# Ten of twelve heads turned on VectorE in pairs, three shared banks, and new orders of work

## The diff under test

VectorE turns ten heads instead of eight, two heads with one instruction (five of 128x1024 where there were eight of 128x512); TensorE transposes two heads instead of four. The bank of these transposes is given up: there are three misc banks, and the transposes take turns in two of them with the other uses. The step that finds the shares of the heads (the reciprocals of the sums, zero for empty rows) is cut in two. A transfer of moved blocks is 10 heads wide instead of 8. The first layer's value weights are staged in `blocks` and not in `probT`. The orders on all five queues are new; the orders before stand in the listing above, and only the new ones are shown here.

```diff
...
-MOVED = 8
+MOVED = 10
...
+PAIR = 2
...
-MISC = {"rows": (0, 1), "qk": (0, 1, 0), "out": (1, 1), "v": (0, 1)}
+MISC = {"rows": (0, 2), "qk": (2, 0, 1), "out": (2, 1), "v": (2, 0), "turn": (0, 1)}
...
-        probT_bank = psum("probT_bank")
...
-        misc_bank = [psum(f"misc_bank{i}") for i in range(2)]
+        misc_bank = [psum(f"misc_bank{i}") for i in range(3)]
...
-                   probT[:, :, :, :].rearrange("p a b c -> p (a b c)")[:, 0:CH * H],
+                   blocks[:, :, :].rearrange("p a b -> p (a b)")[:, 0:CH * H],
...
-                sync.wait_ge(heads_ready, u.before(1).count(PARTS, 1))
-                sync.wait_ge(blocks_done, u.count(MOVED, MOVED))
+                sync.wait_ge(heads_ready, u.before(1).count(PARTS, PARTS))
+                sync.wait_ge(blocks_done, u.count(MOVED // PAIR, MOVED // PAIR))
...
             def slot(unit):
                 for stage, role, i in (
+                    (write_share, output, 0), (store, late, 0), (spread_share, output, 0), (move_blocks, attend, 2),
+                    (move_blocks, attend, 0), (move_blocks, attend, 1), (move_blocks, attend, 3),
...
             def slot(unit):
                 for stage, role, i in (
+                    (add_half, attend, 2), (add_half, attend, 3), (add_rest, attend, 0), (add_half, attend, 4),
+                    (add_half, attend, 5), (add_half, attend, 6), (add_half, attend, 7),
+                    (add_output_bias, attend, 0), (add_rest, attend, 1), (add_half, attend, 8),
+                    (add_half, attend, 9), (heads_low, output, 0), (add_half, attend, 10), (add_half, attend, 11),
+                    (heads_low, output, 1), (invert_deviation, norm, 0), (add_rest, attend, 2),
+                    (add_half, project, 0), (add_half, project, 1),
...
-                    act.wait_ge(blocks_done, before.count(MOVED, of + 1))
+                    act.wait_ge(blocks_done, before.count(MOVED // PAIR, of // PAIR + 1))
...
             def copy_probT(u, step):
...
-                if u.k == 0 and n == 0:
-                    act.wait_ge(vo_low_done, 2)
...
-                                     probT_bank[:, :], ACT.Copy).then_inc(act_copy_done, 1)
+                                     misc_bank[MISC["turn"][n]][:, :], ACT.Copy).then_inc(act_copy_done, 1)
             def normalise(u, i):
...
             def slot(unit):
                 for stage, role, i in (
+                    (normalise, project, 1), (exps, attend, 0), (rows_high, project, 0), (rows_high, project, 1),
+                    (exps, attend, 1), (exps, attend, 2), (exps, attend, 3), (copy_probT, output, 10),
+                    (exps, attend, 4), (exps, attend, 5), (copy_probT, output, 11), (exps, attend, 6),
+                    (load_rows, norm, 0), (exps, attend, 7), (exps, attend, 8), (exps, attend, 9),
+                    (load_bias, project, 0), (copy_qk, project, 0), (heads_high, output, 0), (copy_qk, project, 1),
+                    (exps, attend, 10), (heads_high, output, 1), (exps, attend, 11), (copy_qk, project, 2),
+                    (normalise, norm, 0),
...
-            def turn_blocks(u, step):
-                if step == 0:
+            def turn_blocks(u, pair):
+                if u.k == 0 and pair == 0:
+                    dve.wait_ge(vo_low_done, 2)
+                if pair == 0:
...
-                dve.wait_ge(exp_done, u.count(2 * HEADS, 2 * step + 2))
-                n = TILES * TILES * HEAD
-                nc.vector.transpose(blocks[:, :, step * n:(step + 1) * n].rearrange("p a (b i) -> p b a i", i=HEAD),
-                                    prob[:, (u.k * HEADS + step) % PROB, :, :].rearrange("p q (k a i) -> p (q k) a i", k=TILES, a=QUADS)
+                dve.wait_ge(exp_done, u.count(2 * HEADS, 4 * pair + 4))
+                n = PAIR * TILES * TILES * HEAD
+                at = (u.k * HEADS + PAIR * pair) % PROB
+                nc.vector.transpose(blocks[:, :, pair * n:(pair + 1) * n].rearrange("p a (b i) -> p b a i", i=HEAD),
+                                    prob[:, at:at + PAIR, :, :].rearrange("p h q (k a i) -> p (h q k) a i", k=TILES, a=QUADS)
...
             def find_share(u, _):
...
+            def make_share(u, _):
...
             def slot(unit):
                 for stage, role, i in (
+                    (mean, project, 0), (mean, project, 1), (add_value_bias, attend, 0), (add_value_bias, attend, 1),
+                    (negate_scores, attend, 0), (negate_scores, attend, 1), (negate_scores, attend, 2),
+                    (negate_scores, attend, 3), (result, late, 0), (rows_low, project, 0), (find_share, output, 0),
+                    (result, late, 1), (rows_low, project, 1), (make_share, output, 0), (turn_share, output, 0),
+                    (negate_scores, attend, 4), (negate_scores, attend, 5), (negate_scores, attend, 6),
+                    (negate_scores, attend, 7), (turn_blocks, attend, 0), (turn_blocks, attend, 1),
+                    (negate_scores, attend, 8), (turn_blocks, attend, 2), (scale_heads, output, 0),
+                    (negate_scores, attend, 9), (turn_blocks, attend, 3), (turn_blocks, attend, 4),
+                    (scale_heads, output, 1), (negate_scores, attend, 10), (negate_scores, attend, 11),
+                    (statistics, norm, 0), (statistics, norm, 1),
...
             def transposes(u, step):
...
-                pe.wait_ge(act_copy_done, u.count(TURNED, n))
...
-                        mm = nc.tensor.transpose(probT_bank[:, k * N + q * P:k * N + (q + 1) * P],
+                        mm = nc.tensor.transpose(misc_bank[MISC["turn"][n]][:, k * N + q * P:k * N + (q + 1) * P],
...
-                    project_v: ("v", values_done, TILES), project_out: ("out", result_done, TILES)}
-            last_use = [None, None]
-            def use_bank(stage, u, i, wait=True):
+                    project_v: ("v", values_done, TILES), project_out: ("out", result_done, TILES),
+                    transposes: ("turn", act_copy_done, TURNED)}
+            last_use = [None, None, None]
+            def use_bank(stage, u, i):
+                if stage is transposes:
+                    i -= MOVED
...
-                if wait and last_use[bank] is not None:
+                if last_use[bank] is not None:
...
             def slot(unit):
                 for stage, role, i in (
+                    (project_keys, attend, 1), (weigh_values, late, 1), (project_keys, attend, 2),
+                    (project_v, attend, 0), (project_v, attend, 1), (scores, attend, 0), (project_out, late, 0),
+                    (transpose_rows, project, 0), (project_out, late, 1), (transpose_rows, project, 1),
+                    (scores, attend, 1), (transposes, output, 10), (transposes, output, 11),
+                    (project_queries, project, 0), (project_keys, project, 0), (project_queries, project, 1),
+                    (scores, attend, 2), (weigh_values, output, 0), (project_queries, project, 2),
...
```

More of the change, by code:

```diff
@@ L270, in slot @@
                 for stage, role, i in (
-                    (spread_share, norm, 0), (move_blocks, ahead, 1), (move_blocks, ahead, 0),
-                    (move_blocks, ahead, 2), (move_blocks, ahead, 3), (store, norm, 0), (write_share, ahead, 0),
+                    (write_share, output, 0), (store, late, 0), (spread_share, output, 0), (move_blocks, attend, 2),
+                    (move_blocks, attend, 0), (move_blocks, attend, 1), (move_blocks, attend, 3),
                 ):
```

## What the kernel has to compute

```python
def gnn(x, bias, Wq, Wk, Wv, bv, Wo, bo):          # x: (32, 256, 384)
    q = (x @ Wq.T).reshape(b, n, 12, 32)
    k = (x @ Wk.T).reshape(b, n, 12, 32)
    v = (x @ Wv.T + bv).reshape(b, n, 12, 32)
    scores = jnp.einsum('bqhd,bkhd->bhqk', q, k) * 384 ** -0.5 + bias[:, None]
    row_nonzero = jnp.any(scores != 0, axis=-1, keepdims=True)
    p = jnp.nan_to_num(jax.nn.softmax(jnp.where(row_nonzero, scores, -jnp.inf), axis=-1))
    return jnp.einsum('bhqk,bkhd->bqhd', p, v).reshape(b, n, 384) @ Wo.T + bo

h = jnp.maximum(_layernorm(x), 0.0)
x = x + gnn(h, adj + adj, ...)                     # layer 0
h = jnp.maximum(_layernorm(x), 0.0)
x = x + gnn(h, adj, ...)                           # layer 1
```

## Baseline

| | |
|---|---|
| Median of three runs | 1541.04 us (1540.31 to 1543.13) |
| Profiled execution, own time | 1543.57 us |
| Profiled execution, span | 1541.8 us |
| TensorE matmul busy | 1461.1 us, 95% |
| VectorE busy | 1294.2 us, 84% |
| GpSimd busy | 1278.9 us, 83% |
| ScalarE busy | 1220.1 us, 79% |
| Mean granted TensorE clock | 0.988 |

### Its profile

How to read it: one execution, slowest core, us unless ns; L and a number is a source line. 1 busy time by engine, 2 the same in 40 slices (tenths; PEclk the granted TensorE clock), 3 DMA queues, 4 the chain that set the end, 5 groups by cost and what they waited for, 6 DMA issues and landing times.

```text
span 1541.8 us, 43365 instructions
## 1 busy us (share of the span) xinstructions
PE 1461.1 (95%) x13312; PEld 1200.3 (78%) x13312; DVE 1294.2 (84%) x4614; ACT 1220.1 (79%) x3913; POOL 1278.9 (83%) x1674
## 2 busy tenths in 40 slices
PE   6999999999999999999999999999999999999985
PEld 5787787877887877887887877887887887888764
DVE  6788898888898888898898888888888888888882
ACT  6778878878887887887887788788788788788772
POOL 4888888888888888888888888888888888888883
PEclk9999999999999999999999999999999999999996
DMA  5544545645545545545545545546455555455453
GB/s 188 138 108 121 146 122 135 145 120 134 138 117 140 138 121 143 133 120 142 136 122 144 124 123 141 136 126 148 119 129 138 133 130 138 117 144 135 96 127 93
DMA packets 116391, 202.36 MB, mean 131 GB/s; under 512 B 30656, under 2 KB 83392, under 8 KB 116160
## 3 DMA queue, kind: packets, MB, share of 16 engines
q1 hardware_dynamic: 99840, 179.92, 47.8%
q10 hardware_dynamic: 16320, 19.66, 4.2%
HBM read 51.64 MB, written 13.63 MB: 42 GB/s over the span
## 4 chain that ended last, share of the span: by engine, by line
PE 66%; SPq 12%; DVE 11%; DMA 5%; issue 4%; ACT 2%; POOL 0%; DVEq 0%; POOLq 0%; ACTq 0%
PE misc_bank L700 21%; SPq L230 11%; PE misc_bank L731 11%; PE misc_bank L719 10%; PE score_bank L637 10%; PE values_bank L659 9%; DMA moved<-blocks 4%; DVE neg L530 4%; PE probT_bank L649 3%; DVE blocks L542 3%; ACT prob L410 2%; DVE values L514 2%; PE misc_bank L680 2%; DVE largest L550 1%; DVE rowsT_low L505 1%
## 5 line engine op out<-in xcount | busy, mean ns | idle before, releaser
L410 ACT ACTIVATE prob<-neg,guard 128x256 f32<-128x256 f32 x1536 | 762.6, 502 | 112.5 <-DVE guard L530 106.1
L530 DVE CUSTOM_DVE_ANT_0 neg<-score_bank,bias 128x256 f32<-128x256 f32 x1536 | 554.6, 416 | 46.0 <-PE score_bank L637 42.7
L315 POOL TENSOR_TENSOR half<-neg 128x256 f32<-128x256 f32 x768 | 546.6, 737 | 54.2 <-DVE guard L530 49.0
L542 DVE STREAM_TRANSPOSE blocks<-prob 128x512 f32<-128x512 f32 x512 | 327.0, 678 | 8.5 <-ACT prob L410 8.0
L410 ACT ACTIVATION_READ_ACCUMULATOR prob<-neg,guard 128x1 f32 x1536 | 295.2, 192 | 0.0
L322 POOL TENSOR_TENSOR half<-half 128x512 f32<-128x512 f32 x192 | 246.7, 1285 | 28.1 <-POOL half L315 0.9
L332 POOL TENSOR_TENSOR headsT_low<-headsT,headsT_high 128x512 fp32r<-128x512 f32 (+1 forms) x128 | 129.8, 1014 | 119.4 <-ACT headsT_high L450 119.0
L637 PE MATMUL score_bank<-qk 32*128 32x256 f32 x3072 | 221.5, 402 | 7.1 <-DVE guard L530 7.1
L637 PEld LDWEIGHTS score_bank<-qk 32*128 32x128 f32 x3072 | 139.7, 185 | 62.2 <-issue 49.5
L421 ACT ACTIVATE probT<-probT_bank 128x512 f32<-128x512 f32 x256 | 152.5, 596 | 39.9 <-PE probT_bank L649 39.9
L649 PE MATMUL probT_bank<-identity,prob 128*128 128x128 f32 x1024 | 158.5, 278 | 2.0 <-ACT probT L421 2.0
(11 more groups left out here) (89 smaller groups left out, 3619.8 us busy)
## 6 DMA issues: line engine op xcount, KB each, us to landing
moved<-blocks SPq DMA_DIRECT2D x1024, 128.0 KB, 2.4
sharesT<-share_dram SPq DMA_DIRECT2D x256, 96.0 KB, 2.4
out<-rows SPq DMA_DIRECT2D x32, 384.0 KB, 3.0
rows<-x ACTq DMA_DIRECT2D x30, 384.0 KB, 3.2
bias<-adj ACTq DMA_DIRECT2D x30, 256.0 KB, 2.9
share_dram<-share_rows SPq DMA_DIRECT2D x64, 16.0 KB
rows<-x SPq DMA_DIRECT2D x2, 384.0 KB, 6.4
neg<-w0q SPq DMA_DIRECT2D x1, 576.0 KB, 4.7
```

Source lines behind the costliest of these rows:

```text
L315: nc.gpsimd.tensor_tensor(half[:, step % GROUP, :, :], n[:, :, 0:N // 2], n[:, :, N // 2:N], ALU.add).then_inc(half_done, 1)
L410: nc.scalar.activation(prob[:, (u.k * HEADS + step) % PROB, q, :], neg[:, step % NEG, q, :], ACT.Exp, scale=-1.0, bias=guard[u.k % 2][:, s ...
L530: nc.vector.tensor_tensor_reduce(out=neg[:, step % NEG, q, :], in0=score_bank[step % GROUP][:, q * N:(q + 1) * N], in1=bias[u.t % GRAPHS][ ...
L542: nc.vector.transpose(blocks[:, :, step * n:(step + 1) * n].rearrange("p a (b i) -> p b a i", i=HEAD), prob[:, (u.k * HEADS + step) % PROB ...
```

## Expected

The prediction took TensorE to bound the kernel, with VectorE nearly level after the change: 64 units of 22.35 us, 1430 us, plus 54 us of filling and draining gave 1484 us, 8 times in 10 between 1450 and 1535.

## Measured

Change in run time: +0.96%.

| | Before | After |
|---|---|---|
| Median of four runs | 1542.09 us (1540.31 to 1544.71) | 1557.21 us (1555.9 to 1558.24) |
| Ratio to before, 95% interval | | 1.0096 (1.0078 to 1.0115) |
| Span of the profiled execution | 1541.8 us | 1554.6 us |

What follows compares the result with a forecast made beforehand.

Steps and rivals of the forecast that it cites:

- TensorE's relief: On TensorE, two of four groups of head transposes removed per unit: about 1.0 us a unit, 65 us in all.
- VectorE's load: On VectorE, turning ten heads instead of eight: 60 us more, lifting its busy time from 1294.2 to about 1355 us.
- The period of 22.35 us: Time per unit expected after the change, instead of 23.2 us, with TensorE and VectorE nearly level; taken 64 times.
- waits between: Between the nearly level TensorE (21.85 us a unit) and VectorE (21.2 us), waits taking part of the gain: period near 22.35 us.
- The rival: VectorE turns the last pair late, larger moves delay weighing and next turning: 24 us a unit, 1590 us; slower had 0.14.

## Looking back

### Why the prediction was wrong

The main cause of the 1% loss is the size of the moves, 160 KB instead of 128 KB: the changed kernel with 128 KB moves (two of the ten turned heads left out of them) and every instruction kept took 1482.24 us instead of 1557.21. That is 75 us, against a net loss of 15 us.

- **TensorE's relief was right.** Two groups of transposes fewer in each of 64 units were forecast to take 65 us from TensorE; its busy time fell from 1461.1 to 1399.3 us, 61.8 us.
- **VectorE's load was too small.** Forecast was 60 us more, measured are 91.6. The turning is 55.7 us of that, close to the forecast. Another 34 us are the small instruction that forms the shares, 561 ns before and 1094 ns after. This mis-sizing is not why the forecast missed: with 128 KB moves that instruction was as slow, 1115 ns, and the kernel took 1482.24 us. Whether it costs time with 160 KB moves, where it stands on the chain of waits with 4%, no run shows; 0.55 us more VectorE work per unit at another place, ahead of a wait, left the time at 1558.76 us.
- **The period of 22.35 us was the step that failed.** It was TensorE's 22.85 us a unit less 1.0 us for the transposes, plus half a microsecond for "waits between" TensorE and VectorE; the larger moves got no price in it. With 160 KB moves a slot took 23.4 us. With moves as large as before, three slots took 22.15, 22.29 and 22.20 us, and the kernel 1482 us, next to the forecast 1484. That closeness is in part luck: TensorE was busy for 21.4 us of a slot, not 21.85, and the rest was 0.8 us, not the half that was set without a row.
- **The rival named a right path and too high a price.** The prediction's strongest way to a slower kernel had the larger moves hold up the weighing and the next unit's turning, every unit closing through that loop at 24 us, 1590 us in all. In the kernel after, VectorE does wait for the moves before turning, 32.5 us, and it waits 56 us for the shares. Their write is queued behind the moves and lands 3.0 to 3.4 us after its issue in four slots; the queue's wait for it is 154.0 us in all, and 77.2 us with 128 KB moves. The rival left out the shares, and its 24 us a slot was set, not worked out from the moves.

The rows to price it were in the trace of before. Sixteen moves are issued in 10.05 us:

```profile
807.48 10.05 SPq L230 DMA_DIRECT2D moved<-blocks  x16
```

At 128 KB each (131,072 bytes) they ask for 209 GB/s, and in the second half of this time the DMA engines are at 0.92, moving 210 GB/s. Full engines would then give about 228 GB/s, an estimate from these two numbers. A quarter more bytes asks for 261 GB/s; by the estimate the 2.62 MB take 11.5 us, 1.4 us longer than their issuing. After the change the engines, full, gave 204 to 217 GB/s, by which the round takes about 12.5 us. Measured, a move landed 1.5 us later than before (3.9 us against 2.4).

The Trainium skill, page "SBUF — State Buffer", section "Door 1: The DMA port swizzle", says that a transfer on 32 partitions reaches 8 of 16 ports and gives its asymptote as about 218 GB/s. The traces agree in the figure: 204 to 217 GB/s with the engines full, in rounds of moves from 32 partitions to 32. No run here moved the blocks over more partitions, and a round mixes all four groups of 32, so the ports themselves are not shown.

That bytes are the cause, and not the new orders, was also shown on the kernel before: with only its moves enlarged to 160 KB it took 1735.75 us, a ratio of 1.122 (1.1188 to 1.1253). The bytes cost the old kernel 188 us and the changed one, which gives the moves a slot more before the weighing, 75. The new orders' loop from the shares over the scaled heads to the next layer norm was my first explanation and is only a part: scaling by the shares of the unit before saved 44 us with the large moves and 11 to 15 us with the small ones, and taking the layer norm's steps out of the loop made the kernel slower, 1610.64 us. The reason seems to be that they came to stand between the first and the last turning and lengthened the loop through the moves. That last reading rests on that run's chain of waits and was not tested by itself.

### What to carry to other kernels

When work goes from one engine to another, price the transfers that go with it: bytes of one round over the time of its issuing, against the rate at which the DMA share in that window is near 1. Here the queue's average share of the DMA engines, 48% of the span, hid a round at 0.92. A full round delays not only its own transfers but the small ones queued behind it, here the write of the shares (3.1 us to the next step instead of 2.0), and these can sit on another loop; so try the size of the large transfers before rearranging the loop that seems to bind.

### What the runs showed of the hardware

- **A small VectorE instruction waited out a GpSimd one.** The instruction that forms the shares (128x24) took between 172 and 1195 ns. In the timeline of the kernel after it ends with the GpSimd addition beside it, 733.31 and 733.27 us (start us, us, engine line, operation):

```profile
731.98 1.29 POOL L322 TENSOR_TENSOR half<-half 128x512 f32<-128x512 f32 x1
732.14 1.17 DVE L555 SCALAR_TENSOR_TENSOR share<-largest,inverse 128x24 f32<-128x24 f32 x1
```

  The Trainium skill, page "SBUF — State Buffer", section "Who interferes with whom", says that a VectorE instruction with two inputs in SBUF and a GpSimd instruction that reads SBUF exclude each other for a whole instruction. The rows agree: in each of the four slots from 704 to 798 us the two ended within 0.05 us. In the run with the layer norm's steps moved ahead its mean was 439 ns; in two of the three slots there from 700 to 800 us it began 0.43 us before the GpSimd addition ended, and ended 0.04 us after it.
- **A wait of 2 us cost TensorE twice.** In the kernel before with moves of 160 KB, TensorE did about 1.9 us of transposes and then nothing for 2.1 us before one weighing. The granted clock was still 1.00 (2.4 GHz) for the first microsecond of work and then 0.51 for 3.5 us, at the lower level (0.5, 1.2 GHz). Over the kernel the mean clock was 0.944 against 0.988, the weighing's matmuls on moved blocks took 501 ns instead of 385, and TensorE was busy for 73 us more.
- **Two heads in one turning save little.** One instruction of 128x1024 took 1226 ns, two of 128x512 would take 1356 ns by their mean, a tenth more.
